# Three changes of order around ScalarE and TensorE in a three-layer feature-crossing tower

**Profiler page.** How to read it: one execution, slowest core, us unless ns; L and a number is a source line. 1 busy time by engine, 2 the same in 40 slices (tenths; PEclk the granted TensorE clock), 3 DMA queues, 4 the chain that set the end, 5 groups by cost and what they waited for, 6 DMA issues and landing times.

```text
span 716.1 us, 7633 instructions
## 1 busy us (share of the span) xinstructions
PE 671.2 (94%) x2047; PEld 373.4 (52%) x2047; DVE 547.1 (76%) x339; ACT 241.5 (34%) x314; POOL 390.1 (54%) x239
## 2 busy tenths in 40 slices
PE   6677988999999998999999989999999987999997
PEld 6533534655455545555555535555555534554454
DVE  7655859778798978787988878788988887684560
ACT  1223324332352225331623153332533152223421
POOL 6574984557678764577668744532353332531350
PEclk9888999999999999999999999999999999999999
DMA  7699956986399629974699549952999269900000
GB/s 203 170 245 233 239 173 161 234 217 195 96 230 236 204 76 239 247 199 124 151 236 238 171 102 234 249 158 80 211 235 259 80 161 235 237 2 0 0 1 1
DMA packets 51017, 121.02 MB, mean 169 GB/s; under 512 B 11390, under 2 KB 23000, under 8 KB 50885
## 3 DMA queue, kind: packets, MB, share of 16 engines
q1 hardware_dynamic: 43463, 115.88, 64.9%
q10 hardware_dynamic: 3212, 3.77, 1.6%
q0 software_dynamic: 4320, 1.11, 1.5%
HBM read 118.17 MB, written 4.91 MB: 172 GB/s over the span
## 4 chain that ended last, share of the span: by engine, by line
PE 78%; DMA 8%; SPq 4%; ACT 3%; DVE 3%; issue 2%; ACTq 2%; DVEq 0%
PE banks L1105 74%; DMA x0b<-x_dram 4%; SPq L520 3%; DVE prod L1005 3%; DMA w_rows<-in_L_rec_w_dram 2%; ACT high L785 1%; PE banks L1211 1%; ACT banks L742 1%; ACTq L466 1%; DMA x_dram<-turned 1%; PE banks L1205 1%; PE banks L1062 1%; PE banks L1204 1%; SPq L491 1%; PE banks L1207 0%
## 5 line engine op out<-in xcount | busy, mean ns | idle before, releaser
L1105 PE MATMUL banks<-prod,w_whole 128*128 128x512 f32 (+1 forms) x928 | 432.6, 603 | 10.4 <-DVE prod L1005 10.4
L1005 DVE TENSOR_TENSOR prod<-x0rep,banks 128x2048 f32<-128x2048 f32 (+1 forms) x161 | 357.9, 2267 | 45.3 <-PE banks L1105 17.9
L624 POOL TENSOR_TENSOR low<-prod,high 128x1024 fp32r<-128x1024 f32 x96 | 238.6, 2490 | 250.3 <-PE banks L1105 127.2
L1105 PEld LDWEIGHTS banks<-prod,w_whole 128*128 128x128 f32 (+1 forms) x928 | 176.8, 192 | 179.2 <-issue 158.8
L785 ACT ACTIVATE high<-prod 128x1024 fp32r<-128x1024 f32 x128 | 132.7, 1053 | 163.7 <-DVE prod L1005 125.3
L611 POOL DMA_INDIRECT emb<-in_tbl_dram,ids_sb x135 | 150.6, 1116 | 55.1 <-issue 35.5
L1105 PE MATMUL banks<-high,w_high 128*128 128x512 f32 x256 | 126.4, 575 | 16.1 <-ACT high L785 16.1
L1105 PEld LDWEIGHTS banks<-high,w_high 128*128 128x128 f32 x256 | 48.6, 194 | 80.3 <-issue 51.2
L1105 PE MATMUL banks<-low,w_high 128*128 128x512 f32 x256 | 86.7, 430 | 1.4 <-POOL low L624 1.4
L1105 PE MATMUL banks<-high,w_low 128*128 128x512 f32 x256 | 80.9, 397 | 0.0
L1005 DVE TENSOR_TENSOR prod<-x0b,x0a 117x2048 f32<-117x2048 f32 (+1 forms) x28 | 60.9, 2188 | 20.2 <-DMA x0b<-x_dram 10.6
(11 more groups left out here) (79 smaller groups left out, 182.0 us busy)
## 6 DMA issues: line engine op xcount, KB each, us to landing
x0rep<-x_dram SPq DMA_DIRECT2D x312, 256.0 KB, 10.0
x0b<-x_dram SPq DMA_DIRECT2D x49, 468.0 KB
x0a<-x_dram SPq DMA_DIRECT2D x7, 468.0 KB
emb<-in_tbl_dram,ids_sb POOLq DMA_INDIRECT x135
x_dram<-turned SPq DMA_DIRECT2D x24, 78.0 KB
w_cols<-in_L_rec_w_dram ACTq DMA_DIRECT2D x1, 760.5 KB
w_rows<-in_L_rec_w_dram ACTq DMA_DIRECT2D x1, 760.5 KB
w_whole<-in_L_rec_w_dram SPq DMA_DIRECT2D x1, 576.0 KB
```

The lines of the kernel that those rows point to most:

```text
L624: pool.tensor_tensor(low[:, g.low_slot[k], :], prod[:, g.slot + k, :], high[:, g.high_slot[k], :].bitcast(F32), ALU.subtract).then_inc(s_l ...
L1005: dve.tensor_tensor(dst, in0, in1, ALU.mult).then_inc(s_prod, 1)
L1105: mm = pe.matmul(z[l][:, cols], weights, data[:, cols], start=start, stop=stop)
```

**Old kernel.**

| what | value |
|---|---|
| median of 3 runs | 717.88 us (715.11 to 720.45) |
| the profiled execution's own time | 717.9 us |
| its span in the trace | 716.1 us |
| TensorE (PE) busy | 671.2 us, 94% |
| VectorE (DVE) busy | 547.1 us, 76% |
| GpSimd (POOL) busy | 390.1 us, 54% |
| ScalarE (ACT) busy | 241.5 us, 34% |
| L1105 matmuls in the chain that ended last | 74% of the span |
| mean granted TensorE clock | 0.978 |

**Task.**

```python
e = jnp.stack([tbl_0[ids[:, 0]], ..., tbl_38[ids[:, 38]]], axis=1)   # 512 x 39 x 16
x0 = xk = e
for idx, (W, b) in enumerate(params):                  # three layers of 128 maps
    z = jax.nn.relu(jnp.einsum('bhd,bkd,hks->bsd', x0, xk, W) + b[None, :, None])
    if idx != n_layers - 1:
        xk = z[:, :64, :]
        direct.append(z[:, 64:, :])
    else:
        direct.append(z)
z = jnp.sum(jnp.concatenate(direct, axis=1), axis=-1)  # 512 x 256
h = jnp.concatenate([z, dense_ctx], axis=1)
h = jnp.maximum(h @ W_top1 + b_top1, 0.0)
h = jnp.maximum(h @ W_top2 + b_top2, 0.0)
y = h @ W_top3
```

**Change tried.** Three things are changed. The evacuation of a layer 0 that ends a run is left out of that run and issued in the next one, after the highs of its fourth group. ScalarE makes the high of the 64-row tile after the highs of the next group instead of right after its own group's. TensorE adds the lows of a group one group behind it (PASS_LAG 1) instead of two; VectorE still issues its lows two groups behind their products (LOW_LAG 2).

```diff
--- before.py
+++ after.py
@@ -42,7 +42,7 @@
          2: {1: "pool", 3: "dve", 5: "pool", 7: "pool", 18: "dve", 9: "pool", 11: "pool", 13: "pool"}}
 P_RING, B_RING = 8, 4
 H_RING, L_RING = 3, 3
-LOW_LAG, PASS_LAG = 2, 2
+LOW_LAG, PASS_LAG = 2, 1
 AHEAD = 4
 LOW, MANY = 10, 21
 MID = 4
@@ -763,6 +763,16 @@
                     mm = relu(z[l][maps, :], maps, c)
                 mm.then_inc(s_xk[l + 1], 1)
 
+            def stack_high(run, n):
+
+                g, k = run.groups[n], run.groups[n].tiles.index(STACK)
+                act.wait_ge(s_prod, run.products(n))
+                user = run.low_user(n, k)
+                if user:
+                    act.wait_ge(s_low_pass, run.count(cut, *user))
+                act.activation(low[0:MAPS, g.low_slot[k], :], prod[0:MAPS, g.slot + k, :], ACT.Copy
+                               ).then_inc(s_stack, 1)
+
             def groups(run, turn_at, mlp_at=None):
                 def at_once(m):
                     return run.prologue and run.groups[m].layer == 0 or m + 1 == mlp_at
@@ -784,15 +794,15 @@
                                     act.wait_ge(s_low_dve, run.count(dve_low, *user))
                             act.activation(high[:, g.high_slot[k], :], prod[:, g.slot + k, :], ACT.Copy
                                            ).then_inc(s_high, 1)
-                        elif stacked(l, t):
-                            act.wait_ge(s_prod, run.products(n))
-                            user = run.low_user(n, k)
-                            if user:
-                                act.wait_ge(s_low_pass, run.count(cut, *user))
-                            act.activation(low[0:MAPS, g.low_slot[k], :], prod[0:MAPS, g.slot + k, :], ACT.Copy
-                                           ).then_inc(s_stack, 1)
-
+                    if n and STACK in run.groups[n - 1].tiles and run.groups[n - 1].layer:
+                        stack_high(run, n - 1)
+
+
+                    if not run.prologue and n == EVACUATE_LAG[0] - 1:
+                        evacuate(0, run.count(whole, -1), run.b0 + 1)
                     for m, h in enumerate(run.groups[:n + 1]):
+                        if h.layer == 0 and m + 1 == len(run.groups):
+                            continue
                         lag = 0 if at_once(m) else EVACUATE_LAG[h.layer]
                         if h.tiles == GROUPS[h.layer][-1] and n == min(m + lag, len(run.groups) - 1):
                             evacuate(h.layer, run.count(whole, m), run.block(m))
```

**Predicted.** TensorE was taken to bound the kernel, busy 671.2 of 716.1 us. The terms 12.9 + 4.5 + 2 - 2 summed to 17.4 us gained, and the forecast was 700.5 us, range 695 to 708.

**Effect.** The edit saved 2.7% of the run time.

The changed kernel took 698.82 us (698.62 to 699.18, four runs) against 718.63 us before, a ratio of 0.9731 (95% interval 0.9692 to 0.9769), or 19.8 us less. The profiled execution's own span fell from 716.1 to 697.4 us.

The account below looks back on a forecast made before the run.

Parts of the forecast that it names:

- The forecast of 3.2 us at each joint: At each of four joints, TensorE's weight loads sat 3.46 us behind ScalarE's evacuation moves, about 3.2 us too long.
- its sum of 12.9 us: Gain from moving the evacuation four groups on, where ScalarE has spare time: 4 x 3.2 = 12.9 us.
- The forecast of 4.5 us in the bodies from the 64-row tile: Loads idle 1.0 us too long behind the 64-row high; this or half recurs about twice a body, 4.5 us in three.
- the places that were counted as half: Recurrences in the bodies where the wait behind the 64-row high was put at half of 1.0 us.
- The forecast of 2 us from the tail: In the tail, the same wait behind the 64-row tile's high was to give some 2 us.
- The 2 us taken off for lows that are needed a group sooner: Lows needed a group (about 3.2 us) sooner would bring new short waits: 2 us off the gain.
- The slack of the 64-row low: The 64-row low ended at 363.8, its matmul came at 368.5; needed a group sooner, some 1.5 us of slack remains.

**Why the prediction was right in size, and where its sum was wrong.**

**The main cause is the moved evacuation.** The kernel went from 718.63 to 698.82 us. With the evacuation moved alone, and the rest as before, it took 700.6 us beside 721.5 us for the kernel before on the same chip; with everything changed but the evacuation it took 714.29 us beside 697.79 us for the whole change. The groups of tiles are issued in five runs, with four joints between them. ScalarE used to wait at the end of a run for layer 0's last bank and move it (3.8 us of activations) while the highs of the next run (the fp32r copies that TensorE contracts), whose products were ready, stood behind it. TensorE had no matmul for 2.63 us at each of four joints.

**The forecast of 3.2 us at each joint was right in its mechanism; its sum of 12.9 us took the loads' idle for the matmuls', and missed what lay behind it.** The 3.2 us were read from the weight loads, which idled 3.46 us. The matmuls idled 2.63 us, or 10.5 us at four joints: around a joint TensorE was busy 13.37 of 16 us before, and 16.00 of 16 us afterwards at the second and third joints.

```profile
273.04 0.30 PEld L1105 LDWEIGHTS banks<-high,w_high 128*128 128x128 f32 x2 [3.46 <-ACT high L785]
273.04 0.73 PE L1105 MATMUL banks<-high,w_high 128*128 128x512 f32 x2 [2.63 <-ACT high L785]
```

Behind three of the four joints the granted clock also fell to 1.2 GHz for 3.4 us, which costs 1.7 us each, and the forecast had nothing for that. With the idle gone it stayed at 2.4 GHz there. With the program cut at the end of each layer 1, the stage with the third joint thus fell 4.8 us (81.2 to 76.4), where the idle alone would have given 2.6. The Trainium skill says in "TensorE: Matmul & The Clock Gate", Part 1, that the clock gate follows TensorE's own recent activity, with 1.2 GHz as the idle state; this trace agrees, with a mean of 0.89 over the 16 us around an idle joint and 1.00 at every joint without one. One idle joint kept 1.00, so the idle makes the fall possible and not certain.

**The forecast of 4.5 us in the bodies from the 64-row tile is the step that failed.** ScalarE held that tile's high until a slot was free, and the next high stood behind it; this was to cost 1.0 us, or half of it, some twice a body. The high, made a group later and nothing else changed, gave 720.05 us against 721.5 us, a ratio of 0.9978 (0.9944 to 1.0013). The 1.0 us was read from the loads' idle again, 1.20 us; the matmuls idled 0.38 us at that place, once in each of three bodies (1.1 us), and not at all at the places that were counted as half:

```profile
363.18 0.73 PE L1105 MATMUL banks<-high,w_high 128*128 128x512 f32 x2 [0.38 <-ACT high L785]
```

Those waits did go, but the three stages without a joint took 226.0 us before and 226.3 us with the whole change: TensorE's matmuls now wait there for lows instead (0.63 and 0.26 us for the 64-row low, 0.64 us for one of GpSimd). With all of the change but the lag of one, the three stages took 224.9 us, so the earlier highs gave about 1 us there and the lag took it back. On top of the moved evacuation the high of the 64-row tile may be worth some us (700.6 to 696.5 us on one chip, the intervals overlap).

**The forecast of 2 us from the tail was too small.** The stage with the fourth joint and the tail's first layers fell 10.3 us (81.7 to 71.4): 2.6 us of idle and 1.7 us of clock at the joint, a wait of 0.44 us behind the 64-row tile, and a stall of 3.59 us with 3.4 us at 1.2 GHz behind it:

```profile
605.55 2.00 ACT L785 ACTIVATE high<-prod 128x1024 fp32r<-128x1024 f32 x2 [5.90 <-issue]
606.66 1.22 PE L1105 MATMUL banks<-high,w_high 128*128 128x512 f32 x2 [3.59 <-ACT high L785]
```

In that stall ScalarE made no high for 5.90 us, released by nothing that the profile shows, though the product that it copies had been there since 594.6 us. The pause was not taken away by the change: the changed kernel has one of 7.65 us in the tail, and with the evacuation moved alone it was 11.01 us. What changed is what TensorE had to do meanwhile. In both of these kernels it had whole tiles to contract and lost nothing; with the lag changed alone it lost 1.61 us, with the 64-row high moved alone 3.92 us. Why ScalarE pauses, and why at that place, was not tried.

**The 2 us taken off for lows that are needed a group sooner were about right in the trace, and too small for the times to show.** The matmuls of the changed kernel waited 2.6 us for lows from the first joint on, in five pieces, where those of the kernel before waited for none. With and without the lag of one the kernel took 697.79 and 697.28 us on one chip. The slack of the 64-row low shrank from 4.7 to 1.35 us, about as forecast. Alone, the lag gave 711.28 us (710.0 to 718.54) against 721.5 us, much of it in the tail (81.7 to 76.0 us in the profiles), where the moved evacuation has the gain already, so the two do not add: 20.9 us for the evacuation alone and 10.2 us for the lag alone, against 21.7 us for the whole change beside the kernel before on its chip. Why the lag helps the tail was not settled; its 64-row high waited less for a slot (60.2 us over the run against 89.1), and part of it is a clock that happened not to fall.

**What the sum left out on the other side was the giveback.** TensorE, no longer held, reached VectorE's next products sooner, and its matmuls waited 1.13 us for one in each of the stages of the first two joints. In the changed kernel VectorE waited 4.54 us for the operand of a layer 0 product, then took 4.37 us over a product that takes 2.28 us elsewhere, with a GpSimd low beside it:

```profile
168.77 2.38 POOL L624 TENSOR_TENSOR low<-prod,high 128x1024 fp32r<-128x1024 f32 x1
168.94 4.37 DVE L1015 TENSOR_TENSOR prod<-x0b,x0a 117x2048 f32<-117x2048 f32 x1 [4.54 <-DMA x0b<-x_dram]
...
175.64 2.84 PE L1115 MATMUL banks<-prod,w_whole 117*128 117x512 f32 x6 [1.13 <-DVE prod L1015]
```

The columns are start, duration, engine and instruction, and in brackets the idle before it. The waits of VectorE for that transfer rose from 10.6 us in 5 pieces to 32.0 us in 17. At the first joint 1.1 us of the waits for lows came on top. That these waits are what gave back part of the gain at the first two joints is read from the trace; no run took the transfer's lateness away.

The forecast, 700.5 us, came out close because the misses cancelled. By the matmuls' own idle and the clock, in us:

| term | forecast | read from the two traces |
|---|---|---|
| idle at four joints | 12.9 | 10.5 |
| clock, four stretches of 3.4 us at 1.2 GHz | 0 | 6.8 |
| 64-row tile in three bodies | 4.5 | 1.1 |
| tail: the stall and two waits of 0.44 us | 2 | 4.5 |
| new waits for lows | -2 | -2.6 |
| new waits for VectorE's products | 0 | -2.3 |
| sum | 17.4 | 18.0 |

The spans differ by 18.7 us, and the traces show another 0.4 us less idle ahead of the first joint. The ends of matmuls are modelled in the profile, so what the terms leave open is not a finding.

**What to carry to other kernels.**

Where an in-order engine serves two consumers, look at the ends of loops and runs: a "do it now, the run is over" for one of them can hold up ready work for the other, and an idle of 2.6 us there cost 4.3 where the clock fell behind it. Read an idle's price from the side of the engine that does the work: the loads idled 3.46 and 1.20 us where the matmuls idled 2.63 and 0.38 us. Then follow it over the stage, to the point where the next late thing would have held the engine anyway. When two repairs each help alone, try them together before adding their gains.

**What the runs showed of the hardware.**

- The fall of the clock behind an idle joint varies from execution to execution: it came behind joints 1, 3 and 4 in the profile of the kernel before, behind the first three with the evacuation put back, behind the second and third with only the lag changed, and behind the second alone with only the 64-row high moved, always behind the same 2.63 us without a matmul. That is 9 of 16 idle joints; at the 20 joints of the five profiles without the idle it never came. In the tail it fell behind idles of 3.59 and 3.92 us, and not behind 1.61 and 1.41 us. The kernel before took 715.11 to 725.79 us over 30 runs, against 697.28 to 699.18 us for the whole change over 8; but the kernel with the lag at two, which has no idle joint either, took 694.22 to 705.15 us over 8.
- A VectorE operation beside a GpSimd one can take longer by all that is left of the latter. In the changed kernel, in the tail:

```profile
584.99 1.21 DVE L964 TENSOR_TENSOR low<-prod,high 128x1024 fp32r<-128x1024 f32 x1
...
585.78 2.65 POOL L624 TENSOR_TENSOR low<-prod,high 128x1024 fp32r<-128x1024 f32 x1 [5.07 <-PE banks L1115]
586.23 3.29 DVE L968 TENSOR_TENSOR low<-prod,low 64x1024 fp32r<-64x1024 f32 x1
```

  The low of the 64-row tile took 3.29 us where 1.22 us is usual: GpSimd's ended at 588.43, and VectorE's 1.09 us later. Over the kernel the mean of this operation was 1219 ns before and 1866 ns with the whole change; with the lag at two and the rest of the change it was 1219 and 1376 ns in two profiles. The Trainium skill says in "SBUF — State Buffer", "SBUF: two separate sides", that a VectorE operation with two SBUF inputs and a GpSimd operation that reads SBUF take their shared port pair as an exclusive lock, not as a split of bandwidth; this row agrees.
